# Third layer: rows of q, k and v and the attention over the batches in one stage, with the angles applied batch by batch

## What was changed

The two stages become one. ScalarE, VectorE and GpSimd work on a batch once its four banks have been evicted, while TensorE goes on with the following batches. VectorE evicts a batch, adds up the rotation of the batch before it, and multiplies the new batch by the cosines. GpSimd clears the scores, then does the crossed halves of each batch; ahead of those of the third batch it does the first batch's products. ScalarE copies v in four parts rather than one. The tables' load is issued at the start of the joined stage. From the last batch's products on, VectorE's work is what it was.

```diff
+def attention_over_batch(nc, m, d, name, w, bias, qkv):
...
+    banks = [(j, c) for j in range(TT) for c in cols]
+    PER = len(banks) // B
...
+                for b in range(B):
+                    if b == 2:
+                        pool.wait_ge(s_rot, 1)
+                        products(pool, 0).then_inc(s_prod, 1)
+                    pool.wait_ge(s_kept, PER * (b + 1))
+                    j = slice(b * L2_HALF, (b + 1) * L2_HALF)
+                    for dst, src in ((lo, hi), (hi, lo)):
+                        last = pool.tensor_tensor(heads(crossed)[:, j, :, dst], x[:, j, :, src], table(sin, b, dst), ALU.mult)
+                    last.then_inc(s_crossed, 1)
+                for s in range(1, LAST):
+                    pool.wait_ge(s_rot, s + 1)
+                    if s >= 2:
+                        pool.wait_ge(s_red, s)
+                    products(pool, s).then_inc(s_prod, 1)
...
                 for b in range(B):
                     j = slice(b * L2_HALF, (b + 1) * L2_HALF)
...
+                    act.wait_ge(s_kept, PER * (b + 1))
+                    act.activation(vc[:, j, :], qkv[:, j, 2 * C:3 * C], ACT.Copy).then_inc(s_v, 1)
...
+
+                def rotated(b):
                     j = slice(b * L2_HALF, (b + 1) * L2_HALF)
                     dve.wait_ge(s_straight, b + 1)
                     dve.wait_ge(s_crossed, b + 1)
                     dve.tensor_tensor(straight[:, j, :], straight[:, j, :], crossed[:, j, :], ALU.add).then_inc(s_rot, 1)
+                dve.wait_ge(loaded, 32)
+                for b in range(B):
+                    for n in range(PER * b, PER * (b + 1)):
+                        i, c = banks[n]
+                        dve.wait_ge(s_sum, n + 1)
+                        dve.tensor_tensor(qkv[:, i, c], acc[:, n % 4, 0:c.stop - c.start], bias[:, c], ALU.add).then_inc(s_kept, 1)
+                    if b:
+                        rotated(b - 1)
+                    dve.wait_ge(s_kept, PER * (b + 1))
+                    j = slice(b * L2_HALF, (b + 1) * L2_HALF)
+                    dve.tensor_tensor(heads(straight)[:, j], x[:, j], table(cos, b, both), ALU.mult).then_inc(s_straight, 1)
+                rotated(LAST)
                 dve.wait_ge(s_cleared, 1)
                 dve.wait_ge(s_rot, B)
                 own.link(products(dve, LAST))
...
-        qkv_tokens(nc, m, "l2_qkv", w.w, w.bias, qkv)
-        attention_over_batch(nc, m, d, "l2_attn", qkv)
+        attention_over_batch(nc, m, d, "l2_attn", w.w, w.bias, qkv)
```

More of the change, by code:

```diff
@@ L1895 @@
 L2_HALF = TT // B
-def qkv_tokens(nc, m, name, w, bias, qkv):
+def attention_over_batch(nc, m, d, name, w, bias, qkv):
     cols = [slice(0, HALF), slice(HALF, 3 * C)]
[L1901 to L1923, removed]
+    banks = [(j, c) for j in range(TT) for c in cols]
+    PER = len(banks) // B
     X = L2_HALF * L2_H
@@ L1931, in attention_over_batch @@
         vc = st.sb("vc", [P, TT, C])
+        acc = st.ps("acc", [P, 4, HALF])
+        s_sum, s_kept = st.sem("sum"), st.sem("kept")
         prod = st.sb("prod", [P, 3, B * L2_HALF * C])
@@ L1978, in _ @@
                     last.then_inc(s_crossed, 1)
-                pool.wait_ge(s_rot, B)
-                for s in range(LAST):
+                for s in range(1, LAST):
+                    pool.wait_ge(s_rot, s + 1)
                     if s >= 2:
@@ L1984, in _ @@
                     products(pool, s).then_inc(s_prod, 1)
-                pool.wait_ge(s_v, 1)
+                pool.wait_ge(s_v, B)
                 pool.wait_ge(s_norm, 1)
@@ L1991, in _ @@
                     weighted(pool, s).then_inc(s_wprod, 1)
+            @block.tensor
+            def _(pe):
+                for n, (j, c) in enumerate(banks):
+                    if n >= 4:
+                        pe.wait_ge(s_kept, n - 3)
+                    for ct in range(CT):
+                        last = pe.matmul(acc[:, n % 4, 0:c.stop - c.start], m.hT[:, ct, j * P:(j + 1) * P], w[:, ct, c],
+                                         start=ct == 0, stop=ct == CT - 1)
+                    last.then_inc(s_sum, 1)
             @block.scalar
             def _(act):
-                act.activation(vc[:, :, :], qkv[:, :, 2 * C:3 * C], ACT.Copy).then_inc(s_v, 1)
+                for b in range(B):
+                    j = slice(b * L2_HALF, (b + 1) * L2_HALF)
+                    act.wait_ge(s_kept, PER * (b + 1))
+                    act.activation(vc[:, j, :], qkv[:, j, 2 * C:3 * C], ACT.Copy).then_inc(s_v, 1)
                 act.wait_ge(s_shift, 1)
@@ L2030, in _ @@
                 dve.wait_ge(s_norm, 1)
-                dve.wait_ge(s_v, 1)
+                dve.wait_ge(s_v, B)
                 own.link(weighted(dve, LAST))
```

## What the kernel has to compute

```python
def _L2_attn_ref(hidden_states, qkv_w, qkv_b, out_w, out_b):
    ...
    S, B, E = hidden_states.shape
    H = NUM_HEADS
    D = E // H
    qkv = jnp.einsum('sbe,ef->sbf', hidden_states, qkv_w) + qkv_b
    q, k, v = jnp.split(qkv, 3, axis=-1)
    ...
    inv_freq = 1.0 / ROPE_BASE ** (jnp.arange(0, D, 2, dtype=jnp.float32) / D)
    freqs = jnp.arange(S, dtype=jnp.float32)[:, None] * inv_freq
    ...
    q = q * cos + _rotate_half(q) * sin
    k = k * cos + _rotate_half(k) * sin
    scale = 1.0 / jnp.sqrt(jnp.array(D, dtype=hidden_states.dtype))
    scores = jnp.einsum('sbhd,tbhd->bhst', q, k) * scale
    ...
    attn = jax.nn.softmax(scores, axis=-1)
    ctx = jnp.einsum('bhst,tbhd->sbhd', attn, v).reshape(S, B, E)
    return jnp.einsum('sbe,ef->sbf', ctx, out_w) + out_b
```

## Baseline

| | us |
|---|---|
| Median of 3 runs | 1419.8 (1415.13 to 1422.33) |
| Profiled execution, its own time | 1415.51 |
| Span of its profile | 1414.1 |
| PE (TensorE matmul) busy | 1001.9 (71%) |
| DVE (VectorE) busy | 955.7 (68%) |
| ACT (ScalarE) busy | 570.2 (40%) |
| POOL (GpSimd) busy | 348.2 (25%) |

### Profiler output for the unedited kernel

The page is one execution under the profiler, slowest core; times in us unless marked ns, Lnnn a source line. Parts: engine busy times, 40 slices in busy tenths (PEclk is TensorE's granted clock), DMA queues, the critical chain, the costliest instruction groups (busy, mean ns, idle before and its releaser), DMA issues. The chain is left out here.

```text
span 1414.1 us, 17060 instructions
## 1 busy us (share of the span) xinstructions
PE 1001.9 (71%) x5446; PEld 638.2 (45%) x5446; DVE 955.7 (68%) x2009; ACT 570.2 (40%) x1352; POOL 348.2 (25%) x289
## 2 busy tenths in 40 slices
PE   0067774858999999997686757044687774899765
PEld 0044443423555555655444534031465663666434
DVE  7658887779877888884489964858633235355466
ACT  5225564432555564557335721011122220255462
POOL 0000000004322223220027720620477770000041
PEclk9978997779999999999699989566789896699888
DMA  9400000300100100000628750007478756000000
GB/s 375 201 2 2 2 3 1 119 8 1 45 1 15 45 1 16 1 1 1 233 74 303 266 215 6 1 24 266 144 232 258 246 186 245 1 3 3 1 1 30
DMA packets 46970, 126.47 MB, mean 89 GB/s; under 512 B 8427, under 2 KB 14403, under 8 KB 44931
## 3 DMA queue, kind: packets, MB, share of 16 engines
q1 hardware_dynamic: 36131, 93.91, 19.0%
q0 software_dynamic: 10752, 31.47, 6.8%
HBM read 93.77 MB, written 31.85 MB: 89 GB/s over the span
## 5 line engine op out<-in xcount | busy, mean ns | idle before, releaser
L1453 POOL DMA_INDIRECT l_moe_got<-routed_rows,l_moe_get x96 | 99.6, 1037 | 191.4 <-DVE l_moe_get L1729 162.8
L1520 PE MATMUL l_moe_banks<-l_moe_xsT,l_moe_wt 128*88 128x128 f32 (+1 forms) x768 | 112.4, 295 | 10.0 <-issue 9.8
L1462 POOL DMA_INDIRECT routed_out<-l_moe_y,l_moe_put x96 | 97.2, 1013 | 45.2 <-issue 21.0
L1520 PEld LDWEIGHTS l_moe_banks<-l_moe_xsT,l_moe_wt 128*88 128x88 f32 (+1 forms) x768 | 101.4, 185 | 12.2 <-issue 12.1
L1233 ACT ACTIVATE l2f_raw<-l_attn_banks,l_attn_bias 128x128 f32<-128x128 f32 (+1 forms) x128 | 53.1, 426 | 105.4 <-DVE l_attn_bias L1307 105.4
L295 DVE TENSOR_TENSOR_SCAN gains_f<-gains_dec,gains_f 128x256 f32<-128x256 f32 x128 | 88.7, 751 | 7.3 <-ACT gains_f L336 7.0
L1743 DVE CAST l_moe_put<-l_moe_got 64x1 uint32<-64x1 f32 (+1 forms) x128 | 18.8, 147 | 110.2 <-ACT l_moe_half L1627 100.2
L1292 DVE TENSOR_TENSOR tok<-l_attn_banks,l2a_raw 64x512 f32<-64x512 f32 x128 | 88.1, 688 | 1.7
L1620 ACT ACTIVATE l_moe_xsT<-l_moe_banks 128x256 f32<-128x256 f32 x96 | 36.6, 382 | 128.4 <-PE l_moe_banks L1509 128.0
L1265 POOL TENSOR_TENSOR l_attn_k<-tok 128x512 f32<-128x512 f32 x32 | 46.1, 1439 | 151.2 <-DVE tok L1292 151.2
L1265 POOL TENSOR_TENSOR l_attn_q<-tok 128x512 f32<-128x512 f32 x32 | 47.2, 1474 | 142.7 <-DVE tok L1292 142.7
(11 more groups left out here) (362 smaller groups left out, 2487.9 us busy)
## 6 DMA issues: line engine op xcount, KB each, us to landing
l_moe_wt<-in_l_w_e SPq DMA_DIRECT2D x64, 304.0 KB, 3.9
l_moe_wt<-in_l_w_e SPq DMA_DIRECT2D x32, 512.0 KB, 4.8
routed_out<-arrivals_zeros SPq DMA_DIRECT2D x28, 512.0 KB, 13.9
l_moe_wt<-routed_out SPq DMA_DIRECT2D x6, 768.0 KB, 7.4
l_moe_wt<-routed_out SPq DMA_DIRECT2D x4, 1024.0 KB, 9.4
l1a_w_q<-in_l_w_q SPq DMA_DIRECT2D x4, 512.0 KB, 5.3
l1a_w_k<-in_l_w_k SPq DMA_DIRECT2D x4, 512.0 KB, 6.7
l1a_w_v<-in_l_w_v SPq DMA_DIRECT2D x4, 512.0 KB, 8.0
```

What stands on the lines that cost most here:

```text
L1453: pool.indirect_dma_start(got[:, u % RING, :], None, routed.rows, bass.IndirectOffsetOnAxis(ap=get[:, u:u + 1], axis=0)).then_inc(gathered ...
L1462: pool.indirect_dma_start(routed.out, bass.IndirectOffsetOnAxis(ap=put[:, u:u + 1], axis=0), y[:, u % STORES, :], None).then_inc(scattered ...
L1520: last = pe.matmul(banks[0:rows_i, 2 + u % 2, n * P:(n + 1) * P], wt[:, u % ring, at:at + rows_i], xsT[:, u % 2, ct, :], start=ct == 0, st ...
```

## A guess before measuring

It took the stage's engines to work one after another, with 19.0 us on the path. Products 11.4 us earlier, less 1.5 us for interference and early products, gave net 10 us: 1419.8 - 10 = 1409.8 us, range 1404 to 1415.

## Timing with the edit

Change in run time: -0.77%.

Over 20 runs each, the kernel before took 1423.43 us (median, 1415.13 to 1432.9) and the changed kernel 1412.66 us (1402.94 to 1422.98). The ratio is 0.9923, with a 95% interval of 0.9894 to 0.9952: faster, by about 11 us. Ratios leave out executions in a slower state, and they are not the quotient of the two medians.

A forecast was written before the change was run, and what follows sets the result against it.

The forecast's parts named there:

- The sum for the products' start: From the first batch's eviction, about 866.8 us: 6.7 us evictions plus 16.4 us turning, so products near 889.9 us, 11.4 earlier.
- The premise that no engine works beside another: In the q, k, v stage: TensorE's matmuls, then table load and turning, leaving 19.0 us on the path before the products.
- that evictions beside GpSimd, and the first products put between, would cost 1.5 us: In the joined stage: 1.5 us taken off the gain for evictions slowed by GpSimd and its first-batch products between turnings.
- That the work behind would stay the same: Behind the products: the order stays the same, with no gain or loss counted there.
- its four PSUM banks: At TensorE's q, k, v matmuls: four banks give it a batch of lead, so late evictions should barely stall it.
- The feared way to no gain: Evictions: 6.7 us become about 11, TensorE stalls; gain 3 us or less, 1421 us with worse clock; within 0.5%: chance 0.20.

## Afterwards

### Why the prediction was right

**The outcome.** Forecast were 1409.8 us, a gain of 10 us and a range of 1404 to 1415 us. Measured were 1412.66 us against 1423.43 us, a ratio of 0.9923 (0.9894 to 0.9952), so a gain of 10.8 us. The forecast time lies 2.9 us below the measured one although the gain was larger than forecast, because it started from a median of 3 executions (1419.8 us) that lay 3.6 us below that of 20.

**The main cause: the turning by angles now runs under TensorE's matmuls.** Turning is what VectorE and GpSimd do to q and k before their products: VectorE multiplies by the cosines, GpSimd multiplies the swapped halves by the sines (the crossed halves), and VectorE adds the two. Between the last PSUM eviction and the last batch's products lay 19.0 us before and 7.5 us after. Kernels that did one part at a time split the stage's 11.8 us (first matmul of q, k and v to the first transposition behind the attention):

| kernel | from last eviction to products, us | stage, us | saved by this step, us |
|---|---|---|---|
| before | 19.0 | 74.9 | |
| one stage, tables loaded early, no overlap | 16.5 | 72.4 | 2.5 |
| and GpSimd's crossed halves beside TensorE | 11.0 | 66.9 | 5.4 |
| the change: VectorE's multiplications and additions and the first products too | 7.5 | 63.1 | 3.9 |

So 9.3 of 11.8 us come from overlap. In the trace of the change the first batch came out 0.7 us late at a lower granted clock, which is taken off in its row; counted from the first batch's last eviction the three steps are 2.5, 5.5 and 4.6 us, 12.5 us together. In whole times, the joined stage without overlap took 1.0007 of before (0.9968 to 1.0047), and the change, timed beside it, 0.9931 (0.9893 to 0.9969).

**The sum for the products' start came out, in part by chance.** The prediction let the work begin once the first batch's banks are evicted, and added three batches' evictions (6.7 us) and all of the turning (16.4 us): 23.1 us, so products 11.4 us earlier. From the first batch's last eviction (885.45 us) to the products (908.42 us) it was 23.0 us; before, from 866.75 to 901.25 us, 34.5 us. So they came 11.5 us earlier. Evictions came to 6.4 us and VectorE's turning to 14.4 us, the same as before the change, the time in which GpSimd holds it up included. The 16.4 us held also two waits of 1.0 us each for a crossed half. In the change one of them was gone, and one of 1.3 us for TensorE had come: that the two nearly cancel was not foreseen. The premise that no engine works beside another was too wide as well: before the change VectorE evicted beside TensorE, and VectorE and GpSimd turned side by side. What stood apart was TensorE from the turning.

**Wrong step: that evictions beside GpSimd, and the first products put between, would cost 1.5 us.** Neither did. Evictions beside GpSimd kept their 0.69 us (512 columns) and 0.42 us (256 columns). With the first batch's products put back behind all crossed halves the stage took 64.0 us against 63.1 us, so placing them early gained 0.9 us. That the work behind would stay the same was also a little off: from the start of the last batch's products to the transposition it was 31.6 us in place of 32.6 us, since those products, now free of GpSimd, took 2.29 us and not 3.38 us. So the stage gained 11.5 and 1.0 us and lost 0.7 us to the clock, 11.8 us in all, and 12.6 us in a second trace of the change, where 10 were forecast.

**TensorE was not stalled**, as the prediction expected from its four PSUM banks. From the first batch's last eviction to the last one of all it was 15.48 us before the change and 15.48 us after it, at a granted clock of 1.00 in both. Only the first batch differed: it came out 8.48 us after the first matmul at a granted clock of 0.69, in place of 7.77 us at 0.75, that is with more of it at the lower level of 1.2 GHz, and 7.73 us in a second trace of the change. TensorE had been idle for 6.65 us ahead of it in all three; why the clock differed stays open.

**The feared way to no gain did not come about.** The prediction's strongest rival needed evictions to stretch by 1.67 times beside GpSimd and to stall TensorE by it; they kept their 0.69 and 0.42 us. The factor was read from additions, whose two inputs both lie in SBUF; an eviction reads one input from PSUM.

### What to carry to other kernels

Where two engines do elementwise work only after the last of several PSUM evictions, start it after the first batch of them. Price the overlap by the engine that evicts: its own evictions that remain, plus the work, plus its waits; here that sum met the trace within 0.2 us, partly because a wait that went and one that came nearly cancelled. A slow-down of one kind of instruction beside GpSimd should not be carried over to another kind without looking at where its inputs lie. When whole times vary by 10 us from a stage that nobody touched, compare the touched stage in the traces, and time the partial versions side by side before a ratio is believed.

### What the runs showed of the hardware

**VectorE and GpSimd take turns by whole instructions when both read from SBUF.** An addition of 1.23 us that started 0.14 us after a GpSimd product of 2.33 us took 3.27 us: 2.19 us until the other had ended, and 1.08 us more. With that product moved away the addition took 1.23 us, and the last batch's products, now behind GpSimd's by 0.02 us, took 4.46 us in place of 2.29 us; the sum of both stretches stayed within 0.13 us. Evictions (one input in PSUM) beside GpSimd ran at 0.69 us, and GpSimd's crossed halves (128x512) took 1.03 us beside an eviction and 1.03 us with VectorE idle. The Trainium skill, "SBUF — State Buffer", section "Who interferes with whom", says the same: a VectorE instruction with two SBUF inputs contends with a GpSimd one that reads SBUF, and whichever issues first holds the shared ports for its whole length; one with at most one SBUF input, outside the two-port modes, doesn't contend. The traces agree with both halves of it.

**An early stage has two lengths, 10 us apart.** With a mean granted clock of 0.76 or 0.77 between 210 and 310 us, against 0.70, the next layer's matmuls for k began at 306.8 to 308.8 us and not at 317.9 to 319.9 us, in programs whose work there is the same. Four of the eight traces had the shorter length and four the longer. They part between 200 and 220 us, where the granted clock was 1.00 in the four shorter ones and 0.61 to 0.66 in the longer. All these values but the 1.00 lie between the two levels of the clock, 1.2 and 2.4 GHz. In the 50 us before, TensorE had been busy for 36 to 37 us in all eight. What chooses between the two lengths was not found.
